# Eight-core conv-attention kernel: convolution products split in float16 instead of float32r, strips copied by ScalarE, and six value tiles turned among the last head's products

## The edit

The split parts of the inputs and weights become float16, in place of float32r. As float16 has a short exponent, the kernel now works out two scales that are powers of two: one from the sum of the absolute values of the weights of q and k, laid on the raw inputs as they are copied into `dx`, and one from the sum of squares of the convolution's weights (fetched a second time as `s_flat`), laid on `wch` and `wcl`. The bias takes the same scale, and the exponential takes it back. The copies of strips 0 to 4 go from GpSimd to ScalarE, the first four of them during the first two heads, with memory of their own; strips 5 and 6 stay with GpSimd. The turns and windows of value tiles 0 to 4 move from the seam behind the last product into the last head; tile 5 stays in the seam. The first six tiles all use one bank.

```diff
+WPART, WFREE = 112, NO * KH * NO // 112
+EXPONENT = 0x7F800000
+SMALLEST = 2.0 ** -40
+WTOP = 2.0 ** 15
...
 ONCE = {0: [("soft_max", UNITS - 2)], 1: [("soft_exp", UNITS - 2)], 2: [("probs", UNITS - 2)],
-        3: [("soft_max", UNITS - 1)], 4: [("soft_exp", UNITS - 1), ("strip", 5)], 6: [("probs", UNITS - 1)],
+        3: [("soft_max", UNITS - 1)], 4: [("soft_exp", UNITS - 1)], 6: [("probs", UNITS - 1), ("strip", 5)],
         8: [("strip", 6)]}
...
-    out = [("single",), ("w", ZERO)] + [("raw", 0, n) for n in range(4)]
+    out = [("single",), ("sum_sq",)] + [("raw", 0, n) for n in range(3)] + [("largest",), ("w", ZERO), ("raw", 0, 3)]
     out += [("spin_raw", 16), ("xf", 0, 0), ("qk", 0, 0), ("comb", HALF)]
             (1, 3): [("raw", 2, 3), ("xf", 1, 3)], (2, 1): [("xf", 2, 2)], (2, 3): [("xf", 2, 3)],
-            (2, 4): [("strip", t) for t in range(4)]}
+            (0, 6): [("strip", 0)], (1, 0): [("strip", 1)], (1, 5): [("strip", 2)], (1, 6): [("strip", 3)],
+            (2, 4): [("pads",), ("turn", 0), ("windows", 0)], (2, 5): [("turn", 1), ("windows", 1), ("turn", 2), ("windows", 2)],
+            (2, 6): [("strip", 4), ("turn", 3), ("windows", 3), ("turn", 4), ("windows", 4)]}
     mid = {(0, 3): [("raw", 1, 0)], (0, 4): [("raw", 1, 2)], (1, 2): [("raw", 2, 0)], (1, 3): [("raw", 2, 2)]}
...
                 prep += 1
-    out += [("turn", 0), ("windows", 0)]
     out += [("evac", NH - 1, INF)]
-    out.append(("strip", 4))
     g = UNITS - 4
-    out += [("turn", 1), ("turn", 2), ("spin", 3), ("soft_max", g), ("soft_max", g + 1), ("spin", 6), ("soft_exp", g),
-            ("soft_exp", g + 1), ("turn", 3), ("spin", 3), ("probs", g), ("windows", 1), ("probs", g + 1),
-            ("windows", 2), ("turn", 4), ("windows", 3), ("turn", 5), ("windows", 4), ("windows", 5)]
+    out += [("spin", 3), ("soft_max", g), ("soft_max", g + 1), ("spin", 6), ("soft_exp", g), ("soft_exp", g + 1),
+            ("spin", 3), ("probs", g), ("probs", g + 1), ("turn", 5), ("windows", 5)]
     for k in range(NCH + 2):
...
+        ones = sb("ones", [128, 128])
+        sc = sb("sc", [128, 12])
+        gk = sb("gk", [128, NP]); wsc = sb("wsc", [128, NP])
+        wmax = sb("wmax", [WPART, 1])
+        strips = [sb(f"strip{t}", [CA, NB1 * SR * QW]) for t in range(STRIPS - 1)]
         with ExitStack() as conv_ctx:
             pl = conv_ctx.enter_context(nc.sbuf_tensor("pl", [128, NP, PN], F32))
-            qkh, qkl = (conv_ctx.enter_context(nc.sbuf_tensor(n, [128, NP, PN], F32R)) for n in ("qkh", "qkl"))
-            wch, wcl = (conv_ctx.enter_context(nc.sbuf_tensor(n, [128, 2 * NP - 1, YT * 2 * NO], F32R))
+            qkh, qkl = (conv_ctx.enter_context(nc.sbuf_tensor(n, [128, NP, PN], F16)) for n in ("qkh", "qkl"))
+            wch, wcl = (conv_ctx.enter_context(nc.sbuf_tensor(n, [128, 2 * NP - 1, YT * 2 * NO], F16))
                         for n in ("wch", "wcl"))
         vl = sb("vl", [NQ, VR, 4, 128], F16)
-        strips = [sb(f"strip{t}", [CA, NB1 * SR * QW]) for t in range(STRIPS)]
-        assert 2 * VR * 4 * 128 * 2 + 2 * NB1 * SR * QW * 4 <= (6 + 4 + 2 + NP) * PN * 4
+        strips.append(sb("strip4", [CA, NB1 * SR * QW]))
+        assert 2 * VR * 4 * 128 * 2 + NB1 * SR * QW * 4 <= (6 + 4 + 2) * PN * 4
         z_sb = sb("z_sb", [CA, 2, CB * NH * T * T])
...
+        s_abs = ev[0:CA, 0, 0:NH * KH]
+        s_flat = pl[:, :, :].rearrange("p k n -> p (k n)")[0:WPART, TWO * PN:TWO * PN + WFREE]
+        def expo(n):
+            return sc[:, n:n + 1].bitcast(I32)
+        q_abs, q_pow, q_scale = 0, 1, 2
+        z_rest, z_sq, z_inv, z_scale, z_pow, lg_scale, lg_back = range(3, 10)
         names = """
-         x_in0 x_in1 x_in2 x_in3 w_dm_in w_qk_in w_in const_ok dm_pad_ok wqk_pe wqk_ok wt_pe wch_ok wcl_ok tap_ok tapd_ok ring_ok comb_ok
+         abs_ok sum_mm sc_ok wmax_ok wmax_mm z_ok2 wsc_ok w_flat_in back_ok x_in0 x_in1 x_in2 x_in3 w_dm_in w_qk_in w_in const_ok dm_pad_ok wqk_pe wqk_ok wt_pe wch_ok wcl_ok tap_ok tapd_ok ring_ok comb_ok
          quant_ok quant_ok2 prep_pe prep_ok bias_ok
...
+        def win_bank(q):
+            return win_ps[0] if q < VR else win_ps[q % 3]
         def win_v(q):
-            return win_ps[q % 3][0:NQ, 0:4 * CA].rearrange("p (b c) -> p b c", c=CA)
+            return win_bank(q)[0:NQ, 0:4 * CA].rearrange("p (b c) -> p b c", c=CA)
             e.wait_ge(strip_ok, t + 1)
+        def strip_src(t):
+            return bass.AP(xp, 2 * T * t * WP, [[HP * WP, CA], [T, NB1], [WP, SR], [1, QW]])
+        def strip_dst(t):
+            return strip_buf[t % STRIPS].rearrange("p (b y x) -> p b y x", y=SR, x=QW)
...
             e.dma_start(s_raw, w_dm.rearrange("o c y x -> o (c y x)")).then_inc(w_dm_in, 16)
+            e.dma_start(s_flat, w_dm.rearrange("o c y x -> (o c y x)").rearrange("(p n) -> p n", p=WPART))\
+             .then_inc(w_flat_in, 16)
...
             const(e.memset(xp_v[C:CA, PAD:PAD + H, PAD:PAD + W], 1.0))
+            const(e.memset(ones[:, :], 1.0))
+            for k in range(NP):
+                const(e.memset(gk[:, k:k + 1], GSCALE[k] * WTOP))
             const(e.memset(bass.AP(pl, INF * PN + TILES - 1, [[NP * PN, 128], [TILES, ROWP]]), 0.0))
...
+            e.wait_ge(z_ok2, 2)
+            e.tensor_tensor(sc[:, z_inv:z_inv + 1], sc[:, z_sq:z_sq + 1], mhalf[:, 0:1], ALU.pow).then_inc(z_ok2, 1)
             e.wait_ge(tap_ok, 2)
+            def pads():
+                e.wait_ge(xf_ok, XF_OPS * (NH - 1) + XF_READY[INF])
+                const(e.memset(vh[:, :, :, CA:128], 0.0))
+                const(e.memset(vl[:, :, :, CA:128], 0.0))
+                assert made[0] == N_WIN
             def strip_part(t):
-                if t == 0:
-                    e.wait_ge(qk_lo, NP * NH)
-                    const(e.memset(vh[:, :, :, CA:128], 0.0))
-                    const(e.memset(vl[:, :, :, CA:128], 0.0))
-                    assert made[0] == N_WIN
-                elif t in (2, 3):
-                    e.wait_ge(conv_ok, NP * (NH - 1) + (1 if t == 2 else 5))
-                elif t == 4:
-                    e.wait_ge(al_ok, 2 * UNITS)
-                elif t >= STRIPS:
-                    e.wait_ge(win_ok, 7 * (t - STRIPS + 1))
-                src = bass.AP(xp, 2 * T * t * WP, [[HP * WP, CA], [T, NB1], [WP, SR], [1, QW]])
-                dst = strip_buf[t % STRIPS].rearrange("p (b y x) -> p b y x", y=SR, x=QW)
-                e.tensor_copy(dst, src).then_inc(strip_ok, 1)
-                if t == 4:
+                if t == STRIPS - 1:
+                    e.wait_ge(conv_ok, NP * NH)
                     const(e.memset(tok[:, :, :, C:CA], 1.0))
                     assert made[0] == N_ALL
+                elif t >= STRIPS:
+                    e.wait_ge(win_ok, 7 * (t - STRIPS + 1))
+                    e.wait_ge(strip_ok, t)
+                    e.tensor_copy(strip_dst(t), strip_src(t)).then_inc(strip_ok, 1)
...
                     e.wait_ge(conv_ok, gg - NP + 1)
-                e.tensor_tensor(qkl[:, k, :], pl[:, k, :], qkh[:, k, :].bitcast(F32), ALU.subtract).then_inc(qk_lo, 1)
+                e.tensor_tensor(qkl[:, k, :], pl[:, k, :], qkh[:, k, :], ALU.subtract).then_inc(qk_lo, 1)
...
                 e.transpose(PS[6 + m][0:C, 0:C], s_qkv[:, m, :], ident[0:C, 0:C]).then_inc(wqk_pe, 1)
+            e.wait_ge(abs_ok, 1)
+            for f in range(2):
+                for h in range(NH):
+                    last = e.matmul(gn_ps[64 * f:64 * f + 64, 4:5], s_abs[:, h * KH:(h + 1) * KH], mhalf[0:CA, 0:1],
+                                    start=(h == 0), stop=(h == NH - 1))
+            last.then_inc(sum_mm, 1)
             spin(8, tok1_ps)
+            e.wait_ge(sc_ok, 2)
+            e.matmul(gn_ps[:, 8:9], ones[:, :], sc[:, q_pow:q_pow + 1], start=True, stop=True).then_inc(sum_mm, 1)
...
                 last.then_inc(raw_mm, 1)
+            def largest():
+                e.wait_ge(wmax_ok, 1)
+                e.matmul(gn_ps[:, 12:13], ones[0:WPART, :], wmax[:, :], start=True, stop=True).then_inc(wmax_mm, 1)
...
                     e.wait_ge(raw_ok, 4 * NH)
-                elif q == 1:
+                elif q <= VR:
+                    e.wait_ge(vl_ok, q)
+                elif q == VR + 1:
                     conv_released(e, NP * NH - 3)
-                elif q == 2:
+                elif q == VR + 2:
                     conv_released(e, NP * NH - 2)
                     o = (bx * SR + T * by) * QW
-                    last = e.transpose(win_ps[q % 3][0:NQ, b * CA:(b + 1) * CA],
+                    last = e.transpose(win_bank(q)[0:NQ, b * CA:(b + 1) * CA],
                                        strip_buf[t % STRIPS][:, o:o + NQ], ident[0:CA, 0:CA])
...
+            def largest():
+                e.wait_ge(w_flat_in, 16)
+                e.activation(s_flat, s_flat, ACT.Square, accum_out=wmax[:, :]).then_inc(wmax_ok, 1)
             def weights_high(k):
+                if k == ZERO:
+                    e.wait_ge(wsc_ok, 1)
```

(69 more changed lines are left out.)

## The computation

```python
x = x + conv_hybrid(_gn(x), w_qkv, b_qkv, w_dm, b_dm, bias_table, w_proj, b_proj)   # x: (8, 96, 56, 56)
...
# conv_hybrid: 3 heads of 32 channels, 7x7 window
qkv = jnp.einsum('oc,bchw->bohw', w_qkv, x) + b_qkv[None, :, None, None]
q, k, v = (qkv[:, 0], qkv[:, 1], qkv[:, 2])
qk = jnp.concatenate([(q * scale).reshape(B * nh, hd, H, W), k.reshape(B * nh, hd, H, W)], axis=1)
attn = jax.lax.conv_general_dilated(qk, w_dm, window_strides=(1, 1), padding=[(PAD, PAD), (PAD, PAD)],
                                    dimension_numbers=('NCHW', 'OIHW', 'NCHW')) + b_dm[None, :, None, None]
attn = attn.reshape(B, nh, WIN * WIN, H, W) + bias_table.T.reshape(1, nh, WIN * WIN, 1, 1)
attn = jax.nn.softmax(attn, axis=2)
vw = jnp.stack([v_pad[..., i // WIN:i // WIN + H, i % WIN:i % WIN + W] for i in range(WIN * WIN)], axis=3)
out = jnp.sum(vw * attn[:, :, None], axis=3).reshape(B, C, H, W)
out = jnp.einsum('oc,bchw->bohw', w_proj, out) + b_proj[None, :, None, None]
...
t = _to_tokens(x)
t = t + attn_without_softmax(_ln_t(t), Wqkv, bqkv, Wff, bff)     # 6 heads of 16
t = t + ffn(_ln_t(t), W1, b1, W2, b2)                            # operands rounded to 8 bits, sums to 16
```

## Where the time went without the edit

| | before |
|---|---|
| device time, median of 3 runs | 304.98 us (303.67 to 307.17) |
| profiled execution: device time, span of its slowest core | 305.62 us, 303.9 us |
| spans of the cores | 298.4 to 303.9 us |
| PE busy | 257.0 us (85%) |
| DVE busy | 217.8 us (72%) |
| ACT busy | 121.0 us (40%) |
| POOL busy | 80.4 us (26%) |
| products of the convolution (L627), three terms | 61.1 + 59.5 + 59.1 us busy, x156 each |
| split of the inputs (L526, GpSimd) | 22.7 us, mean 1264 ns |
| copies of strips (L509, GpSimd) | 13.6 us, mean 1967 ns, x7 |
| rest of the value tiles (L1155, VectorE) | 25.0 us, mean 558 ns, x49 |

### One profiled run, no edit

The page is one execution under the profiler, slowest core; times in us unless marked ns, Lnnn a source line. Parts: engine busy times, 40 slices in busy tenths (PEclk is TensorE's granted clock), DMA queues, the critical chain, the costliest instruction groups (busy, mean ns, idle before and its releaser), DMA issues.

```text
span 303.9 us, 5130 instructions; the slowest of 8 cores (298.4 to 303.9 us)
## 1 busy us (share of the span) xinstructions
PE 257.0 (85%) x1922; PEld 183.6 (60%) x1922; DVE 217.8 (72%) x507; ACT 121.0 (40%) x249; POOL 80.4 (26%) x96
## 2 busy tenths in 40 slices
PE   1996899999998998997994888989999947696771
PEld 0344787667875686776882588658888524343420
DVE  2697699459986798688978776468777641679862
ACT  1260123323334432214130455356766320077882
POOL 8410001213311113113094000075222230134442
PEclk9996679999999999999998655699999975759555
DMA  7700000000000000000000000000000000000111
GB/s 163 160 0 2 1 0 2 0 0 2 0 1 2 0 0 1 2 0 1 2 0 0 0 2 2 1 3 2 2 2 2 2 1 0 0 2 24 43 38 55
DMA packets 3552, 3.98 MB, mean 13 GB/s; under 512 B 2230, under 2 KB 3287, under 8 KB 3479
## 3 DMA queue, kind: packets, MB, share of 16 engines
q1 hardware_dynamic: 3528, 3.66, 5.0%
HBM read 2.45 MB, written 1.20 MB: 12 GB/s over the span
## 4 chain that ended last, share of the span: by engine, by line
PE 39%; DVE 24%; issue 21%; POOL 9%; ACT 3%; DMA 2%; POOLq 0%; DVEq 0%; ACTq 0%
PE bank L627 10%; PE bank L728 6%; PE bank L699 6%; PE bank L717 5%; POOL qkl L526 4%; PE bank L555 3%; POOL trs L532 3%; DVE pl L1024 2%; DMA x<-in_x 2%; DVE tst L1171 2%; DVE al L1150 2%; PE bank L680 1%; DVE lg L990 1%; PE bank L667 1%; PE bank L754 1%
## 5 line engine op out<-in xcount | busy, mean ns | idle before, releaser
L627 PE MATMUL bank<-qkh,wch 128*98 128x392 f32 x156 | 61.1, 392 | 3.1 <-DVE qkl L1077 3.0
L627 PE MATMUL bank<-qkl,wch 128*98 128x392 f32 x156 | 59.5, 381 | 0.0
L627 PE MATMUL bank<-qkh,wcl 128*98 128x392 f32 x156 | 59.1, 379 | 0.0
L526 POOL TENSOR_TENSOR qkl<-pl,qkh 128x465 fp32r<-128x465 f32 x18 | 22.7, 1264 | 111.4 <-ACT qkh L812 111.4
L627 PEld LDWEIGHTS bank<-qkh,wch 128*98 128x98 f32 x156 | 27.1, 174 | 14.0 <-issue 7.3
L1155 DVE TENSOR_TENSOR vl<-bank,vh 100x388 f16<-100x388 f32 x49 | 25.0, 558 | 10.8 <-ACT vh L812 10.8
L627 PEld LDWEIGHTS bank<-qkh,wcl 128*98 128x98 f32 x156 | 27.2, 174 | 6.0
L627 PEld LDWEIGHTS bank<-qkl,wch 128*98 128x98 f32 x156 | 27.1, 174 | 5.0
L699 PE MATMUL bank<-ident,strip 97*100 97x97 f32 x196 | 24.5, 275 | 1.3 <-DVE vl L1155 1.2
L880 ACT ACTIVATE ex<-ex 98x392 f32<-98x392 f32 x12 | 6.4, 530 | 44.7 <-DVE ex L1127 44.7
L812 ACT ACTIVATE vh<-bank 100x388 f16<-100x388 f32 x49 | 21.9, 502 | 3.9 <-PE bank L699 3.5
(11 more groups left out here) (168 smaller groups left out, 508.3 us busy)
## 6 DMA issues: line engine op xcount, KB each, us to landing
out<-xo SPq DMA_DIRECT2D x7, 168.0 KB, 2.0
ah<-in_L_conv_w_dm SPq DMA_DIRECT2D x1, 600.2 KB
x<-in_x SPq DMA_DIRECT2D x1, 504.0 KB, 5.7
x<-in_x SPq DMA_DIRECT2D x1, 336.0 KB, 6.5
x<-in_x SPq DMA_DIRECT2D x2, 168.0 KB, 6.9
ws<-in_L_ffn_W SPq DMA_DIRECT2D x2, 144.0 KB
ws<-in_L_conv_w_qkv SPq DMA_DIRECT2D x1, 108.0 KB
wa<-in_L_attn_Wqkv SPq DMA_DIRECT2D x1, 108.0 KB
```

Of the source, the lines that this page charges most:

```text
L526: e.tensor_tensor(qkl[:, k, :], pl[:, k, :], qkh[:, k, :].bitcast(F32), ALU.subtract).then_inc(qk_lo, 1)
L627: last = e.matmul(conv_bank(gg), wt[:, weight(k, part), y * 2 * NO:(y + 1) * 2 * NO], rhs, start=(part == 0 and y == 0 and term == 0), sto ...
```

## Expected

TensorE was taken to bound the kernel from about 50 to 158 us. Start +3, convolution -9, strip copies -3, value tiles -2 sum to -11 us, from 305 to 294 us, 8 times in 10 between 287 and 302.

## Measured

The edit cost 3.6% of the run time.

The changed kernel took 316.55 us (median of 4 runs, 315.50 to 317.04) against 305.36 us for the kernel before (4 runs): a ratio of 1.036, 95% interval 1.029 to 1.043, so 11.2 us slower. The ratios are taken between executions in which no group of four cores was held back; in the one profiled execution where cores 4 to 7 were (the change with constant scales), core 3 is read for the waits.

A forecast was written before the change was run, and what follows sets the result against it.

The forecast's parts named there:

- the chain that works out the scales: At the start: added work for the scales, counted in order of issue, makes the first product start 3 us later.
- The 9 us of gain in the convolution: In the TensorE-bound stretch: shorter products save 11 us, of which 9 are kept.
- The price: Per 392-column product in the convolution: an estimated 0.17 us in float16 against 0.20 us in float32r, 0.03 us less.
- only a sixth, 2 of 11 us: In the convolution: 9 of 11 us kept, as VectorE and the softmax's round trips become the second limit.
- The rival named in the prediction: Inside the convolution: TensorE waits, its clock falls, costing 17 us, time 311 us; slower by over 1% got 0.07.
- The moved work: End of the last head and seam: strip copies to ScalarE give 3 us, value tiles leaving the seam 2 us.
- strip copies that leave GpSimd: End of the last head: copies go to ScalarE, 2.15 us VectorE steps shorten, giving back about 3 us.
- tiles that leave the seam: Before the value sums: five of the six value tiles leave the seam, a gain of 2 us.

## Afterwards

### Why the prediction was wrong

**The main cause is the chain that works out the scales.** Added alone to the kernel before, it made it 11.9 us slower (316.39 against 304.51 us); replaced by constants in the changed kernel, it gave back 7.8 of the 11.2 us (308.75 against 316.55 us; about 6 us by the ratios to the kernel before, 1.016 and 1.036). The prediction counted this chain, a sum of squares on ScalarE, a matmul, a power on GpSimd and seven small VectorE steps, as 3 us before the first product. That step failed: the first product came 7.4 us later in the mean of the cores, and 7.5 us later with the chain alone. Three things are behind it.

First, the place in the order. The prediction says that it counted in order of issue, but the scale of the weights is taken up by TensorE only behind the first three raw products, and all that follows stands in one line: product, two VectorE steps, a power on GpSimd, two VectorE steps, ScalarE's scaling, VectorE's subtraction, and only then the transform. Core 3 of the changed kernel shows this at the upper clock. Its timeline:

```profile
20.41 0.38 PE L658 MATMUL bank<-wmax,ones 112*128 112x1 f32 x2 [0.90 <-ACT pl L873]
...
21.40 0.57 POOL L524 TENSOR_TENSOR sc<-sc,mhalf 128x1 f32<-128x1 f32 x1 [7.37 <-DVE sc L1069]
...
22.20 0.69 DVE L1075 TENSOR_SCALAR wsc<-gk,sc 128x7 f32<-128x7 f32 x1
...
24.61 0.65 DVE L1119 SCALAR_TENSOR_TENSOR gx<-dx 128x480 f32<-128x480 f32 x1
```

The transform starts at 24.61 us, where it started at 18.22 us on the same core before:

```profile
18.22 0.64 DVE L1024 SCALAR_TENSOR_TENSOR gx<-dx 128x480 f32<-128x480 f32 x1
```

That is 6.4 us later, with the clock at its upper level, 0.4 us of it a later group norm. Only 0.90 us of it is TensorE's wait for the square, which stands on ScalarE behind the two copies of the taps. The second fetch of 600 KB is a small part here: the copies of the taps, which wait for the first fetch, start at 14.9 us in the mean of the cores after and at 14.0 us before, with the cores 1 us and more apart in both (14.1 us in the mean with the chain alone), and on core 3, where they start at 15.5 in place of 12.8 us, the 0.90 us is all that TensorE waits for them. In the kernel with the weights' part of the chain alone the same wait was 0.9 to 3.6 us on five cores.

Second, the clock. TensorE waits 1.13 us near 14 us for VectorE's absolute values, and on 7 of the 8 cores its granted clock is at the lower level (1.2 GHz) from about 15 us on. Core 4, the slowest, then core 3, in 15 to 20 and 20 to 25 us:

```profile
15.00:20.00 5.00, 5.00 (x26) 2.47 (x26) 3.87 (x6) 4.30 (x4) 0.00 (x0) 0.56 0.41 62
20.00:25.00 5.00, 5.00 (x18) 1.66 (x15) 0.17 (x2) 2.52 (x3) 0.00 (x0) 0.50 0.00 0
```

```profile
15.00:20.00 5.00, 4.51 (x22) 1.60 (x20) 3.21 (x6) 4.50 (x3) 0.00 (x0) 1.00 0.40 73
20.00:25.00 5.00, 4.59 (x33) 2.55 (x34) 2.68 (x7) 4.34 (x8) 1.45 (x2) 1.00 0.01 3
```

On core 4 the three raw products take 5.2 us in place of 2.7 on core 3, the product for the weights' scale comes at 24.09 and not 20.41 us, and the transform at 28.50 us: 3.9 us later than on core 3, of which 0.65 us is a later group norm. By the first value sum 2.2 us of it are left (185.2 against 187.4 us), as core 3 has the lower clock later, at its first products (327 ns apart). The kernel before is not free of this either: its clock is at 0.63 to 0.76 in 15 to 20 us on 5 of its 8 cores, but back at 1.00 by 30 us on all five. The rule in the Trainium skill (TensorE: Matmul & The Clock Gate, "What's actually happening") is that the throttled level is the default and activity lifts it. The trace agrees in that seven cores are at 0.50 behind the wait; core 3 had the same wait of 1.13 us and stayed at 1.00, so the wait alone does not decide it. With only the part for the inputs' scale the kernel took 311.58 us, and TensorE was at the lower level in 15 to 20 us on all 8 cores (0.43 us from one matmul of 512 columns to the next); with only the part for the weights' scale it took 312.66 us, and the clock fell behind a wait for the square on five cores. Each part delays the first product, by 3.8 and 4.9 us, and both by 8.3 us.

Third, what comes behind the first product. With the chain alone added, the first value sum is 11.2 us later in the mean of the cores, 3.7 us more than the first product: 1.0 us is lost in the first 36 products, 0.8 us over the next 360, 1.3 us in the 36 behind these, and 0.6 us from the last product to the first value sum. The prediction had no term for this, and why it is so stays open.

No later slack takes the delay in. In the changed kernel the first product is 8.3 us later than with constant scales, the first value sum 8.6 us, and the time is 7.8 us longer.

**The 9 us of gain in the convolution did not come.** With float16 and constant scales, all else in its old place, the kernel took 305.03 against 304.51 us, ratio 1.001 (0.997 to 1.005). Where the gain went is seen on one core (core 3), in the same two kernels:

| | us |
|---|---|
| inside the 38 groups of 12 products before the last one (81.0 for 89.3 us); two groups at the lower clock (305 and 275 ns a piece for 185) are in it with +2.5 | -8.3 |
| between the groups (44.7 for 39.4 us); more waits of TensorE in 60 to 160 us (7.5 for 3.2 us) are in it with +4.3 | +5.3 |
| from the first product to the first of the last group (125.7 for 128.7 us) | -3.0 |

Two steps of the prediction failed here. The price was too good: 0.03 us less a product was forecast, from a 16-bit product of 512 columns scaled by its columns, and 0.020 us was measured at the closest spacing (204 to 184 ns), 0.025 us in the mean over groups of twelve (210 to 185 ns). And of the gain only a sixth, 2 of 11 us, was taken off for waits on VectorE and ScalarE, where more than half was lost to waits and to the clock behind them: 7.8 of the 10.8 us that shorter products alone would have given on this core. TensorE's 97% busy in the heads hid that the other engines were close behind. Part of the longer waits may come from the scales, which this kernel still reads from tiles: ScalarE's copies of raw inputs take 841 ns in place of 752. That was not tried apart. Even the 3.0 us that are left on this core do not show in the time of the slowest one.

**The rival named in the prediction, the clock falling inside the convolution, is real but not the main cause.** The prediction had named it as the way to a slower kernel, at 17 us. It came with waits of over 2 us at few places: with float16 and constant scales two groups of twelve products are at the lower clock, about 2.5 us; in the changed kernel three are (326, 327 and 277 ns a piece on the slowest core), about 4.5 us; in the kernel before none is, between 50 us and the end of the products.

**The moved work was forecast as 5 us of gain and cost 3.7 us** (308.75 us with it, 305.03 without, float16 and constant scales in both). The prediction took 3 us for strip copies that leave GpSimd and 2 us for tiles that leave the seam, and named no price for copies of 1.9 us in ScalarE's queue or for turns that wait for one another; that step failed. The parts that were forecast are there: the two steps at the end of the last head fell from 2.15 to 0.48 us, and the span from the transposes of the last joined products to the first value sum from 11.3 to 8.7 us. What was not counted is the price elsewhere. The first strip copies stand in ScalarE's order in the first two heads at 1.9 us each, one of them right before a ScalarE step of 2.9 us, and the turns in the last head share one bank, so each waits for the split of the one before. The waits of TensorE in 60 to 165 us with constant scales (core 3):

```profile
PE bank L732 <- DVE vl L1208: 4.1, 3, 2.1
PE bank L681 <- ACT w1t L845: 3.9, 1, 3.9
PE bank L642 <- ACT dx L848: 3.8, 1, 3.8
PE bank L698 <- DVE al L1203: 2.6, 1, 2.6
PE bank L658 <- POOL qkl L557: 0.3, 1, 0.3
```

That is 14.7 us, where float16 without the moves had 7.5 us up to 160 us: 4.1 for the turned tiles, and 3.1 more for `w1t` and `dx`. Giving the strips to GpSimd at the same places in the changed kernel did not help (318.29 us, 1.7 us more): a VectorE step of 0.55 us then took 2.22 us beside a copy. How the 3.7 us divide between strips and turns was not tried apart.

Against the forecast of 294 us, then, three terms missed by about 9 us each, measured one by one: the chain (+3 forecast, +11.9 measured), float16 (-9, +0.5) and the moved work (-5, +3.7).

The costs are not simply additive: chain alone 11.9, float16 0, moves 3.7, together 15.6 us, and 11.2 us was measured. With the chain in place, float16 and the moves together cost nothing (316.55 against 316.39 us). The traces show where the two kernels differ: added to the kernel before, the chain costs 3.7 us more behind the first product, and added to the kernel with float16 and the moves 0.3 us (11.2 and 8.6 us at the first value sum). Why stays open.

### What to carry to other kernels

A scale worked out at run time costs not the sum of its operations but its place in the order of in-order engines: follow the one line from its last input to its first use, and look at what the waits do to TensorE's clock in a stretch that is just warmed up. An engine at 97% busy is not the only bound: take the shortest distance to the next engine (here VectorE at 80%) place by place before a cheaper matmul is priced in full. And a long copy that is moved away from one engine needs a place where neither that engine's queue nor its neighbour's port is awaited.

### What the runs showed of the hardware

- Float32r is nearly as fast as float16 for products of 392 columns with 98 weight columns: 204 against 184 ns from start to start at the upper clock (210 against 185 ns in the mean over groups of twelve), 0.33 us for both at the lower. The load of the weights fell from 174 to 132 ns a piece. The Trainium skill (TensorE: Matmul & The Clock Gate, "Back-to-back issue gap") gives columns / 2.4 + 2.5 ns for an isolated matmul at the upper clock, by which 392 columns would take 166 ns (an estimate by that page). In these streams, with a weight load for each product, 184 ns was measured, and the measurement decides.
- ScalarE pays for a scale that is read from a tile: the exponential of 98x392 took 621 ns in place of 530. The Trainium skill (ScalarE: Activation LUTs, "What ACT_TABLE_LOAD costs") puts each such operand at about 93 ns; the traces agree, with 91 ns there and 89 to 91 ns for the copies to `dx` and `wch`.
- A wait of TensorE of 1.13 us near the start was followed by the lower clock for 10 us and more on 7 of 8 cores, and on the eighth, with the same program and the same wait, by the upper clock until its first products.
- A granted clock of 1.00 in the profile's row is not always the upper level near the start: with the inputs' part of the chain alone, core 3 reads 1.00 in 15 to 20 us while matmuls of 512 columns start 0.43 us apart, as on the cores that read 0.50.
